# Local attention scores as one matmul per block of 32 queries

**Trace summary.** How to read it: one execution, slowest core, us unless ns; L and a number is a source line. 1 busy time by engine, 2 the same in 40 slices (tenths; PEclk the granted TensorE clock), 3 DMA queues, 4 the chain that set the end, 5 groups by cost and what they waited for, 6 DMA issues and landing times.

```text
span 5706.8 us, 115296 instructions
## 1 busy us (share of the span) xinstructions
PE 5582.0 (98%) x35008; PEld 3680.7 (64%) x35008; DVE 4101.8 (72%) x8122; ACT 3750.2 (66%) x12585; POOL 2586.7 (45%) x2226
## 2 busy tenths in 40 slices
PE   8999999899999999999999999999999999999998
PEld 4555555476666666666666666666666666666665
DVE  5555555577777777777777777777777777777775
ACT  4555555477667676767676767676767676767675
POOL 2000000165556555556555565555655555555553
PEclk9999999999999999999999999999999999999999
DMA  1000000000000000000000000000000000000000
GB/s 29 5 4 4 4 4 10 21 1 0 0 0 7 11 0 0 0 0 7 11 0 0 0 7 11 0 0 0 7 11 0 0 0 3 5 11 0 0 0 27
DMA packets 45223, 28.81 MB, mean 5 GB/s; under 512 B 19764, under 2 KB 37554, under 8 KB 45106
## 3 DMA queue, kind: packets, MB, share of 16 engines
q1 hardware_dynamic: 45106, 27.57, 1.7%
HBM read 23.37 MB, written 4.19 MB: 5 GB/s over the span
## 4 chain that ended last, share of the span: by engine, by line
PE 82%; ACT 7%; DVE 6%; issue 4%; POOL 0%; DVEq 0%; SPq 0%; ACTq 0%; DMA 0%; POOLq 0%
PE ps L566 14%; PE px L551 7%; PE po L596 7%; PE pj L341 6%; PE po L610 6%; PE ps L413 6%; PE pt L575 6%; PE pj L342 5%; PE pj L343 5%; PE ps L562 3%; ACT prob L1130 3%; PE po L442 3%; PE po L632 2%; PE px L423 2%; PE pt L423 2%
## 5 line engine op out<-in xcount | busy, mean ns | idle before, releaser
L1238 POOL TENSOR_TENSOR qkn<-rot_c,rot_s 128x512 f32<-128x512 f32 x768 | 977.0, 1272 | 1394.7 <-DVE rot_s L876 1394.7
L1130 ACT ACTIVATE prob<-ps,nm 128x128 f32<-128x128 f32 x3840 | 1355.7, 370 | 267.2 <-DVE nm L891 266.4
L1243 POOL TENSOR_TENSOR prob<-prob,ri 128x512 f32<-128x512 f32 x960 | 1001.9, 1044 | 649.8 <-DVE ri L896 649.8
L566 PEld LDWEIGHTS ps<-kT,qT 64*128 64x128 f32 x7680 | 926.9, 187 | 391.8 <-issue 391.8
L566 PE MATMUL ps<-kT,qT 64*128 64x128 f32 x7680 | 1111.0, 285 | 0.0
L903 DVE COPY probT<-pt 128x512 f32<-128x512 f32 x960 | 652.2, 679 | 584.6 <-PE pt L575 584.5
L891 DVE TENSOR_REDUCE nm<-ps 128x4 f32<-128x512 f32 x960 | 658.3, 686 | 357.6 <-PE ps L566 350.0
L1130 ACT ACTIVATION_READ_ACCUMULATOR prob<-ps,nm 128x1 f32 x3840 | 806.8, 210 | 0.0
L575 PEld LDWEIGHTS pt<-identf,prob 128*128 128x128 f32 x3840 | 467.4, 140 | 314.8 <-issue 250.6
L341 PE MATMUL pj<-w_hi,x_lo 128*128 128x512 f32 x1312 | 625.1, 476 | 23.6 <-DVE rot_s L876 22.6
L1104 ACT ACTIVATE sq<-pj 128x512 f32<-128x512 f32 x768 | 461.2, 601 | 209.8 <-PE pj L343 172.7
(11 more groups left out here) (125 smaller groups left out, 8441.8 us busy)
## 6 DMA issues: line engine op xcount, KB each, us to landing
xs<-in_Wqkv SPq DMA_DIRECT2D x15, 256.0 KB, 2.6
stage<-in_Wqkv SPq DMA_DIRECT2D x15, 256.0 KB, 2.7
w_out<-in_Wo SPq DMA_DIRECT2D x6, 512.0 KB
probT<-in_x SPq DMA_DIRECT2D x8, 256.0 KB, 2.8
x<-xin SPq DMA_DIRECT2D x8, 256.0 KB, 2.1
out<-probT SPq DMA_DIRECT2D x8, 256.0 KB, 2.6
w<-in_W SPq DMA_DIRECT2D x6, 341.0 KB
rot_s<-in_a_qkv_w SPq DMA_DIRECT2D x6, 256.0 KB, 3.1
```

The costliest lines, as they stand in the source:

```text
L566: m = pe.matmul(ps[i % 2][:, j * P:(j + 1) * P], qT[r:r + D, c, r0:r0 + P], kT[r:r + D, c, r0:r0 + P], start=False, stop=True, skip_group_ ...
L1130: m = act.activation(prob[:, i % 4, j * P:(j + 1) * P], ps[i % 2][:, j * P:(j + 1) * P], ACT.Exp, bias=nm[:, 4 * i + j:4 * i + j + 1], acc ...
L1238: pool.tensor_tensor(qkn[:, t % 2, c * 512:(c + 1) * 512], rot_c[:, c % 2], rot_s[:, c % 2], ALU.add).then_inc(S["added"], 1)
L1243: pool.tensor_tensor(v, v, ri[:, 4 * i:4 * i + 4].unsqueeze(2).to_broadcast([P, 4, P]), ALU.mult).then_inc(S["pnorm"], 1)
```

**Old kernel.**

| | before |
|---|---|
| median of 3 runs | 5703.46 us (5700.38 to 5707.48) |
| span of the profiled execution | 5706.8 us |
| TensorE matmuls busy | 5582.0 us (98%), 35008 records |
| TensorE weight loads busy | 3680.7 us (64%) |
| VectorE, ScalarE, GpSimd busy | 4101.8, 3750.2, 2586.7 us |
| chain that ended last | PE 82%, ACT 7%, DVE 6%, issue 4% |
| score matmuls (L566) | 14% of the chain, 7680 records, busy 1111.0 us |
| TensorE's granted clock, 1140 to 5660 us | 1.00 of 2.4 GHz |

**Reference program.**

```python
HEADS, DIM_HEAD, WINDOW, QK_SCALE = 16, 64, 32, 8.0

def local_attention(q, k, v):          # after l2norm and rotary of q and k
    b, h, n, d = q.shape
    w = WINDOW
    nw = n // w
    bq = q.reshape(b, h, nw, w, d)
    bk = k.reshape(b, h, nw, w, d)
    bv = v.reshape(b, h, nw, w, d)
    def look(t):                       # a block and the one before it
        p = jnp.pad(t, ((0, 0), (0, 0), (1, 0), (0, 0), (0, 0)))
        return jnp.concatenate([p[:, :, :nw], p[:, :, 1:]], axis=3)
    bk2, bv2 = (look(bk), look(bv))
    ...
    mask = (it < jb) | (it > jb + w) | (jb == -1)
    sim = jnp.einsum('bhwie,bhwje->bhwij', bq, bk2) * QK_SCALE
    sim = jnp.where(mask, -jnp.finfo(sim.dtype).max, sim)
    attn = jax.nn.softmax(sim, -1)
    return jnp.einsum('bhwij,bhwje->bhwie', attn, bv2).reshape(b, h, n, d)
```

**Modification.** Each head's 128x128 score matmul becomes one matmul per block of 32 queries: the block's 32 queries are the stationary operand (32 columns of the array, so output partitions 32w to 32w+31), and the moving operand is the block's own 32 keys and the 32 before them. The first block of the first tile has only its own keys. In the other tiles the first block is left out, since its output is not used. The rest of the bank keeps what the band matmul wrote.

```diff
                 r0 = kt * KT_STEP
                 for j in range(4):
                     c, r = PAIRS // 2 * (g // 2) + j, (g % 2) * D
-                    m = pe.matmul(ps[i % 2][:, j * P:(j + 1) * P], qT[r:r + D, c, r0:r0 + P], kT[r:r + D, c, r0:r0 + P],
-                                  start=False, stop=True, skip_group_check=True)
+                    for w in range(0 if kt == 0 else 1, QTILES):
+
+                        k0, q0 = max(w - 1, 0) * WINDOW, w * WINDOW
+                        k1 = q0 + WINDOW
+                        m = pe.matmul(ps[i % 2][q0:q0 + WINDOW, j * P + k0:j * P + k1], qT[r:r + D, c, r0 + q0:r0 + q0 + WINDOW],
+                                      kT[r:r + D, c, r0 + k0:r0 + k1], start=False, stop=True, skip_group_check=True)
                 m.then_inc(S["scored"], 1)
```

**After the run.** Run time went down by 3.9%.

The changed kernel takes 5492.11 us (median of 4 runs, 5481.33 to 5501.64) beside 5705.47 us for the kernel before: a ratio of 0.961, 95% interval 0.959 to 0.963. The profiled execution has a span of 5499.5 us.

The account below looks back on a forecast made before the run. The prediction took TensorE to bound the kernel: scores would cost 1475 us at 60 ns a record in place of 1037 us, +438 us, giving 6140 us, range 5650 to 6450 us.

Parts of the forecast that it names:

- the 53 ns that the prediction gave one stream of 64 columns: Local attention's new score matmuls: each record streams 64 keys at 0.83 ns a moving column, taking 53 ns.
- TensorE bounds the kernel before: Where the change acts, TensorE is busy for 98% of the span and holds 82% of the chain that ended last.
- the count of records: Local attention scores: 256 matmuls an item in place of 80, so 24576 records in place of 7680.
- break-even at 42 ns a record: Local attention scores: the old cost of 1037 us spread over 24576 new records gives 42 ns each.
- a pace of 60 ns for small operands: New score records: each costs 60 ns, as in the product with V; 1475 us in all, +438 us.
- The 28 ns that the prediction put beside each score stream: Old score records on TensorE: of 135 ns each, 107 ns stream 128 columns and some 28 ns stand beside.
- the milder case of 47 ns a record: New scores: one matmul's two records run in turn, only neighbouring matmuls overlap; 93 ns a pair, +118 us.
- The rival, that the weight load sets the pace: New scores: loading 32 columns sets 35 ns a record, 860 us in all, near 5525 us; faster overall: 0.25.
- what the scores cost on TensorE go to the end almost whole: Local attention, 960 steps of nearly unbroken matmuls: a change in TensorE's score time reaches the kernel's end almost whole.

**Why the prediction was wrong.**

The forecast was 438 us slower; the kernel got 213 us faster. It did so because the blocks of 32 queries lie in different columns of the array, and their float32 streams run at the same time: three records start some 7 ns apart, and a round of three takes 56 ns, hardly more than the 53 ns that the prediction gave one stream of 64 columns. That takes 479 us off TensorE, of which 213 us reach the end. Two runs show the cause. With the same matmuls in an order that sends eight records in a row to the same columns, a step's scores took 1.07 us in place of 0.57 and the kernel 5783.5 us. With the order kept and each stream doubled to 128 keys, a round took 109 ns and the kernel 5709.5 us, as before the change. So it takes both, the tiles side by side and the shorter streams.

- **Right: TensorE bounds the kernel before, and the count of records.** 24576 records came, and break-even at 42 ns a record was a sound measure; the trace shows 573 / 24576 = 23 ns.
- **Wrong, and the step that failed: a pace of 60 ns for small operands.** The prediction divided the length of the product with V (0.48 us) by its 8 records, and took the 60 ns as a cost of each load and matmul pair that smaller operands don't lower. The starts in that same trace lie in four pairs, one record for each half of the array. After the first gap of 133 ns the pairs are some 82 ns apart, which is hardly more than the stream of 96 columns alone (80 ns): both halves work at once. The rest of the 0.48 us, some 150 ns, is a fixed part, about 50 ns ahead of the second pair and 94 ns behind the last stream. The 28 ns that the prediction put beside each score stream were the same mistake: full records start 112 ns apart, 5 ns beyond the 107 ns of the stream, and some 190 of the 1086 ns stand once in the group. A fixed part of a group, spread over its few records, was multiplied by three times as many. By the starts, eight rounds of 53 to 56 ns and 150 ns beside them would have been 0.57 to 0.60 us a step (an estimate, made afterwards, that takes three tiles to overlap as V's two do), 550 to 575 us in all; 573 us came, where the prediction had 1475 us.
- **Wrong: the milder case of 47 ns a record.** It let the two records of one matmul follow each other in their tile and only neighbouring matmuls overlap. The records of one tile do follow each other, 56 ns apart, but three tiles ran together through the whole group, since the program's order goes round them.
- **The rival, that the weight load sets the pace, had the right side and nearly the right time by the wrong cause, which is luck.** It gave the load of 32 columns 35 ns a record, for 5525 us. The run with twice the stream and the same loads took 109 ns a round in place of 56, so the load isn't the limit. Its time came close because it overrated the scores (860 us against 573 us) and counted nothing for what is given back.
- **Not foreseen: over half of the gain is given back.** The prediction let what the scores cost on TensorE go to the end almost whole. Of 479 us, the local part kept 226 us. Waits for the other engines took about 120 us more. A wait at the head of each item took 48 us: TensorE's program is longer and is brought in anew for each item, 493 packets in place of 35; without any scores 31 packets came and the wait was gone. Half clock (TensorE at 1.2 in place of 2.4 GHz) took 58 us more, in 32 stretches in place of 3, each behind an idle time of 1.2 us or more. These three make 226 of the 253 us that are missing; the other 27 us stay unexplained.
- **Where those waits come from was tested for one of them.** In every item ScalarE has the gelu with two table loads of 1.28 us, and TensorE then waits 1.75 us on average for a copy behind it. With the gelu left out of both kernels the change is worth 291 us in place of 213, and the half-clock time fell from 130 to 14 us. The rest of the waits (rot_s, x_lo, the divided probabilities) wasn't tested apart, nor was the longer program by itself: it was seen only together with other changes, but in each of the four kernels that have it, at 44 to 49 us in the whole local part, and in none of the three with the shorter program. That the fetches cause the wait is therefore likely and not shown.

The Trainium skill, "TensorE: Matmul & The Clock Gate", Part 3, gives 2.38 times for three column tiles of 32 with 512 moving columns. The trace agrees in kind: three records a round of 56 ns, against one every 55 ns where the program sends records to one tile alone. The same part, under "What overlaps and what doesn't", says that matmuls start strictly in the program's order, and that a weight load overlaps a running matmul only in another row group. Here all matmuls of a step lie in the same 64 rows, and their loads of 107 ns each run beside matmuls that start in rounds of 56 ns. And the first block of the first tile, with 32 keys, had all its 8 records started when only 12 of the 18 that stand ahead of its last two had. So the measurement decides against both.

**What to carry to other kernels.**

When a small matmul uses few columns of the array, cut it so that neighbouring matmuls in the program go to different column tiles, the innermost loop running over the tiles, and with as short a moving side as the mask allows. Price a group of matmuls by the distance of the starts inside it, plus one fixed part per group (130 to 190 ns here), and never by its length over its count. Before counting the gain in full, look at the engine that is next behind: at 98% busy before and 573 us of scores left, taking the rest of the scores away altogether would have given only 188 us.

**What the hardware showed that was not expected.**

The column tiles run on by themselves. In the first tile's steps the first block has 32 keys and the others 64. There its eight records start 32 ns apart (the first two 52 ns) and are all started 242 ns after the step's first, when in 187 of the 192 such steps only 12 of the 24 longer records have started, although the last two of the short ones stand behind 18 of them in the program: six records early. With eight records in a row for one tile, the next tile starts with the fifth of them (247 and 253 ns), three records early. What sets how far ahead a tile can run was not tested.

A longer loop seems to cost time by itself. The four kernels with 952 TensorE matmul records per item stand still for about 1 us at the head of each item and have ten packets of 16 KB brought in for it; the three with 600 or fewer have neither. No run lengthened the loop and nothing else.
